# The last two tiles by halves of their columns, the stores in other parts, the last unit but one folded and turned in halves

### What is the reference?

```python
# x (32, 64, 1024) f32, wq (32, 1024, 1024) int32, weight (1024, 1024) f32
def reference(x, scale, wq, wscale, bq, bscale, zp, weight, bias):
    W = weight + einsum('i,ijk->jk', scale * wscale, wq) + dot(scale, zp)
    b = bias + einsum('i,ij->j', scale * bscale, bq) + dot(scale, zp)
    return x + einsum('bsi,oi->bso', x, W) + b
```

### What was edited?

The tiles 46 and 47 (of 0 to 47) of the small ones are loaded in halves of their columns: the first halves of both, then the second halves of both. VectorE works in the same order. TensorE adds and turns the last unit's first half before the last product begins, and its second half inside it, after a quarter and after half of the first 512 tokens' inner loop; of the second 512 tokens, half is done before the second half of the weights is waited for. For the last unit but one, the first transposes back of the unit before it stand ahead of the sum, the sum is folded and turned in halves, and the second half's turn and the second transposes back stand inside its product. The stores, before one of 896 columns for all tokens and then four of 128 columns, become seven.

```diff
--- before.py
+++ after.py
@@ -168,6 +171,8 @@
         BANKS = banks_of(BLOCKS)
         HALVES = halves_of(BLOCKS)
 
+        ADDED_BUT_ONE = HALVES + V
+
 
         first_free = TILES % BIG
         small_places = [(first_free, 0), ((first_free + 1) % BIG, 0), ((first_free + 1) % BIG, 1),
...
@@ -219,17 +224,18 @@
             return y[:, q * QT:(q + 1) * QT, OUT - H:OUT].rearrange("p (h t) o -> p t h o", h=2)
 
 
-        def last_added(s):
-            return turn[:, (V - 1 + s) % 2, 0:BANK // 2]
-
-        def last_folded(s):
+
+        def half_added(v, s):
+            return turn[:, (v + s) % 2, 0:BANK // 2]
+
+        def folded_half(s):
             return folded[:, 0, s * BANK // 2:(s + 1) * BANK // 2]
 
-        def last_w_turned(s):
-            return turn[:, 2 + (V - 1 + s) % 2, 0:BANK // 2].rearrange("k (j r c) -> k j r c", r=2, c=G)
-
-        def last_WT(s):
-            return unit_WT(V - 1)[:, s * KT // 2:(s + 1) * KT // 2, :].rearrange("k j (c r) -> k j r c", r=2)
+        def half_w_turned(v, s):
+            return turn[:, 2 + (v + s) % 2, 0:BANK // 2].rearrange("k (j r c) -> k j r c", r=2, c=G)
+
+        def half_WT(v, s):
+            return unit_WT(v)[:, s * KT // 2:(s + 1) * KT // 2, :].rearrange("k j (c r) -> k j r c", r=2)
 
         def unit_rows(v):
@@ -254,7 +260,7 @@
                 sp.dma_start(stage[0:P:F, :], weight[unit_rows(v), :].rearrange("(c r) k -> c (r k)", r=2)
                              ).then_inc(stage_loaded, 16)
 
-            for s in range(V * NF):
+            for s in range(V * NF - SPLIT):
                 v, i = s // NF, s % NF
 
                 sp.wait_ge(summed, TILES + s - RING + 1 if s >= RING else TILES - BIG + 1 + (s + 1) // 2)
@@ -269,13 +275,37 @@
                     load_stage(v + 1)
 
 
+            for h in range(2):
+                for s in range(V * NF - SPLIT, V * NF):
+                    if h == 0:
+                        sp.wait_ge(summed, TILES + s - RING + 1)
+                    rows = wq[s % NF:N:NF, unit_rows(V - 1), :].rearrange("a (c r) k -> r c a k", r=2)
+                    for r in range(2):
+                        sp.dma_start(half_of(small_tile(s), h)[:, r, :],
+                                     rows[r, :, :, h * (IN // 2):(h + 1) * (IN // 2)]
+                                     ).then_inc(half_loaded[s % NF - NF + SPLIT] if h else small_loaded[s % RING], 16)
+
+            def store(q, start, stop):
+                sp.dma_start(out_rows[:, q * QT:(q + 1) * QT, start:stop],
+                             y[:, q * QT:(q + 1) * QT, start:stop]).then_inc(stored, 16)
+
+
             sp.wait_ge(banks_free, BANKS + (V - 2) * PAIRS)
-            sp.dma_start(out_rows[:, :, 0:OUT - P], y[:, :, 0:OUT - P]).then_inc(stored, 16)
-            for q in range(Q):
-                sp.wait_ge(banks_free, BANKS + (V - 1) * PAIRS + q + 1)
-                sp.dma_start(out_rows[:, q * QT:(q + 1) * QT, OUT - P:],
-                             y[:, q * QT:(q + 1) * QT, OUT - P:]).then_inc(stored, 16)
-            sp.wait_ge(stored, 16 * (1 + Q))
+            store(2, 0, OUT - P)
+
+            sp.wait_ge(banks_free, BANKS + (V - 1) * PAIRS)
+            store(3, 0, OUT - H)
+            store(1, 0, OUT - H)
+
+            sp.wait_ge(banks_free, BANKS + (V - 1) * PAIRS + 1)
+            store(0, 0, OUT)
+            sp.wait_ge(banks_free, BANKS + (V - 1) * PAIRS + 2)
+            store(1, OUT - H, OUT)
+            sp.wait_ge(banks_free, BANKS + (V - 1) * PAIRS + 3)
+            store(2, OUT - P, OUT)
+            sp.wait_ge(banks_free, BANKS + (V - 1) * PAIRS + 4)
+            store(3, OUT - H, OUT)
+            sp.wait_ge(stored, 7 * 16)
 
         @block.gpsimd
         def _(pool):
@@ -360,7 +390,7 @@
                     nc.vector.scalar_tensor_tensor(out=block_W, in0=parted(big_tile(t)), scalar=coef_f[:, i:i + 1],
                                                    in1=block_W, op0=ALU.mult, op1=ALU.add).then_inc(summed, 1)
 
-            for s in range(V * NF - 1):
+            for s in range(V * NF - SPLIT):
                 v, i = s // NF, s % NF
                 part = W(v)
                 if i == 0:
@@ -379,17 +409,28 @@
                     in1=part if i else stage[:, :], op0=ALU.mult, op1=ALU.add).then_inc(summed, 1)
 
 
-            s = V * NF - 1
-            dve.wait_ge(w_added, HALVES + V - 1)
-            dve.wait_ge(small_loaded[s % RING], 16 * (s // RING + 1))
             for h in range(2):
-                nc.vector.tensor_scalar(half_of(last_product, h), half_of(small_tile(s), h),
-                                        coef_f[:, NF - 1:NF], None, ALU.mult).then_inc(last_multiplied, 1)
-
-            dve.wait_ge(w_added, HALVES + V + 1)
-            nc.vector.tensor_scalar(last_folded(1), last_added(1), zp_sum[:, 0:1], None, ALU.add).then_inc(half_folded, 1)
-            dve.wait_ge(w_turned, HALVES + V + 1)
-            nc.vector.tensor_copy(last_WT(1), last_w_turned(1)).then_inc(half_ready, 1)
+                for s in range(V * NF - SPLIT, V * NF):
+                    if h:
+                        dve.wait_ge(half_loaded[s % NF - NF + SPLIT], 2 * 16)
+                    else:
+                        dve.wait_ge(small_loaded[s % RING], 16 * (s // RING + 2))
+                    tile, c = half_of(small_tile(s), h), coef_f[:, s % NF:s % NF + 1]
+                    if s + 1 < V * NF:
+                        part = half_of(W(V - 1), h)
+                        dve.wait_ge(summed, TILES + V * NF - SPLIT)
+                        nc.vector.scalar_tensor_tensor(out=part, in0=tile, scalar=c, in1=part,
+                                                       op0=ALU.mult, op1=ALU.add).then_inc(half_summed, 1)
+                    else:
+
+                        dve.wait_ge(w_added, ADDED_BUT_ONE)
+                        nc.vector.tensor_scalar(half_of(last_product, h), tile, c, None,
+                                                ALU.mult).then_inc(last_multiplied, 1)
+
+            dve.wait_ge(w_added, ADDED_BUT_ONE + 2)
+            nc.vector.tensor_scalar(folded_half(1), half_added(V - 1, 1), zp_sum[:, 0:1], None, ALU.add).then_inc(half_folded, 1)
+            dve.wait_ge(w_turned, ADDED_BUT_ONE + 2)
+            nc.vector.tensor_copy(half_WT(V - 1, 1), half_w_turned(V - 1, 1)).then_inc(half_ready, 1)
 
             for q in range(Q):
                 dve.wait_ge(y_turned, BANKS + (V - 1) * PAIRS + q + 1)
@@ -500,33 +541,45 @@
                                              unit_yT(b)[:, t * P:(t + 1) * P], ident[:, :])
                 mm.then_inc(y_turned, 1)
 
-            def add_last():
-                v = V - 1
-                pe.wait_ge(w_folded, HALVES + v)
-                pe.wait_ge(summed, TILES + V * NF - 1)
-                for s in range(2):
-                    add_half(W(v), s, start=True, stop=False)
-                for s in range(2):
-                    pe.wait_ge(last_multiplied, s + 1)
-                    add_half(last_product, s, start=False, stop=True).then_inc(w_added, 1)
-
-            def add_half(of, s, start, stop):
+            def add_last(s):
+                pe.wait_ge(w_folded, ADDED_BUT_ONE)
+                pe.wait_ge(half_summed, s + 1)
+                add_half(V - 1, W(V - 1), s, start=True, stop=False)
+                pe.wait_ge(last_multiplied, s + 1)
+                add_half(V - 1, last_product, s, start=False, stop=True).then_inc(w_added, 1)
+
+            def add_half(v, of, s, start, stop):
                 for j in range(4):
                     rows = of[:, j % 2 * IN:(j % 2 + 1) * IN].rearrange("p (m h k) -> p h m k", h=2, k=P)
-                    mm = nc.tensor.matmul(last_added(s)[j * G:(j + 1) * G, :], fold[:, :],
+                    mm = nc.tensor.matmul(half_added(v, s)[j * G:(j + 1) * G, :], fold[:, :],
                                           rows[:, j // 2, 2 * s:2 * s + 2, :], start=start, stop=stop)
                 return mm
 
-            def turn_last():
+            def turn_half(v, s):
+                for m in range(2):
+                    mm = nc.tensor.transpose(turn[:, 2 + (v + s) % 2, m * P:(m + 1) * P],
+                                             folded_half(s)[:, m * P:(m + 1) * P], ident[:, :])
+                mm.then_inc(w_turned, 1)
+
+            def add_but_one():
+                v = V - 2
+                pe.wait_ge(summed, TILES + (v + 1) * NF)
+                pe.wait_ge(w_folded, HALVES + v)
                 for s in range(2):
-                    if s == 0:
-                        pe.wait_ge(w_folded, HALVES + V)
-                    else:
-                        pe.wait_ge(half_folded, 1)
-                    for m in range(2):
-                        mm = nc.tensor.transpose(turn[:, 2 + (V - 1 + s) % 2, m * P:(m + 1) * P],
-                                                 last_folded(s)[:, m * P:(m + 1) * P], ident[:, :])
-                    mm.then_inc(w_turned, 1)
```

(100 more changed lines are left out.)

### What did one profiled run look like?

How to read it: one execution, slowest core, us unless ns; L and a number is a source line. 1 busy time by engine, 2 the same in 40 slices (tenths; PEclk the granted TensorE clock), 3 DMA queues, 4 the chain that set the end, 5 groups by cost and what they waited for, 6 DMA issues and landing times.

```text
span 374.4 us, 3386 instructions
## 1 busy us (share of the span) xinstructions
PE 318.0 (85%) x1404; PEld 150.0 (40%) x1404; DVE 286.3 (76%) x111; ACT 78.2 (21%) x114; POOL 30.2 (8%) x30
## 2 busy tenths in 40 slices
PE   0980195599969996899959999999999999989996
PEld 0870192144424442344324443444433333333463
DVE  1104999598968799697959899999998989889701
ACT  1682000211122111302221112311212122121211
POOL 1000000004000300011000411000202020100000
PEclk9997555599999999899969999999999999999999
DMA  8999999999999999999999999999999999999995
GB/s 313 434 431 425 427 431 429 422 428 435 424 425 431 425 426 425 435 422 422 429 432 418 429 427 420 419 422 422 421 418 422 422 420 424 418 421 420 417 416 169
DMA packets 18601, 155.54 MB, mean 415 GB/s; under 512 B 1753, under 2 KB 3929, under 8 KB 6618
## 3 DMA queue, kind: packets, MB, share of 16 engines
q1 hardware_dynamic: 18288, 154.67, 98.7%
q10 hardware_dynamic: 298, 0.66, 0.4%
HBM read 146.94 MB, written 8.39 MB: 415 GB/s over the span
## 4 chain that ended last, share of the span: by engine, by line
DMA 59%; DVE 30%; PE 7%; issue 1%; POOL 1%; SPq 1%; DVEq 0%; ACT 0%; ACTq 0%
DMA ring<-_itok_Bx4096x_dram 56%; DVE y L360 14%; DVE ring L377 14%; PE acc L608 4%; DMA ring<-in_L_cond_weight_dram 3%; PE turn L449 2%; DVE y L355 1%; PE turn L516 1%; POOL ring L298 0%; SPq L240 0%; POOL ring L304 0%; SPq L246 0%; PE acc L595 0%; PE acc L499 0%; ACT wgt L732 0%
## 5 line engine op out<-in xcount | busy, mean ns | idle before, releaser
L360 DVE SCALAR_TENSOR_TENSOR y<-ring,coef_f,y 128x4096 f32<-128x4096 int32 x35 | 157.0, 4484 | 18.1 <-DMA ring<-_itok_Bx4096x_dram 17.4
L545 PE MATMUL acc<-xT,WT 128*128 128x512 f32 x320 | 140.3, 594 | 2.5 <-ACT WT L651 2.5
L377 DVE SCALAR_TENSOR_TENSOR ring<-ring,coef_f 128x2048 f32<-128x2048 int32 x47 | 110.5, 2354 | 9.3 <-DMA ring<-_itok_Bx4096x_dram 5.0
L545 PEld LDWEIGHTS acc<-xT,WT 128*128 128x128 f32 x320 | 59.6, 190 | 74.0 <-issue 74.0
L574 PE MATMUL acc<-xT,wgt 128*64 128x512 f32 x192 | 42.3, 595 | 0.3 <-ACT wgt L676 0.3
L659 ACT ACTIVATE yT<-acc,b_col 128x512 f32<-128x512 f32 x20 | 13.7, 687 | 127.1 <-PE acc L466 95.4
L355 DVE TENSOR_SCALAR y<-ring,coef_f 128x4096 f32<-128x4096 int32 x5 | 11.8, 2353 | 27.5 <-DMA ring<-_itok_Bx4096x_dram 14.5
L449 PE MATMUL turn<-y,fold 128*32 128x512 f32 x80 | 14.5, 860 | 19.1 <-DVE y L360 19.1
L296 POOL TENSOR_TENSOR wgt<-wgt,ident 128x128 f32<-128x128 f32 x5 | 15.0, 3000 | 193.7 <-DMA wgt<-in_L_cond_weight_dram 193.7
L574 PE MATMUL acc<-xT,WT 128*64 128x512 f32 x128 | 28.1, 594 | 0.0
L413 PE MATMUL turn<-ident,y 128*128 128x128 f32 x128 | 17.3, 293 | 10.7 <-DMA y<-in_x_dram 9.7
(11 more groups left out here) (71 smaller groups left out, 159.5 us busy)
## 6 DMA issues: line engine op xcount, KB each, us to landing
ring<-_itok_Bx4096x_dram SPq DMA_DIRECT2D x40, 2048.0 KB, 15.1
ring<-_itok_Bx4096x_dram SPq DMA_DIRECT2D x48, 1024.0 KB, 10.1
y<-in_x_dram SPq DMA_DIRECT2D x4, 2048.0 KB, 15.6
out_dram<-y SPq DMA_DIRECT2D x1, 7168.0 KB, 25.2
wgt<-in_L_cond_weight_dram SPq DMA_DIRECT2D x4, 512.0 KB, 15.7
ring<-in_L_cond_weight_dram SPq DMA_DIRECT2D x6, 256.0 KB, 10.1
out_dram<-y SPq DMA_DIRECT2D x4, 256.0 KB, 2.9
wgt<-in_L_cond_weight_dram ACTq DMA_DIRECT2D x1, 512.0 KB, 12.8
```

What stands on the lines that cost most here:

```text
L360: nc.vector.scalar_tensor_tensor(out=block_W, in0=parted(big_tile(t)), scalar=coef_f[:, i:i + 1], in1=block_W, op0=ALU.mult, op1=ALU.add). ...
L377: nc.vector.scalar_tensor_tensor(out=part, in0=small_tile(s), scalar=coef_f[:, i:i + 1], in1=part if i else stage[:, :], op0=ALU.mult, op1 ...
L545: mm = nc.tensor.matmul(acc[:, q, :], block_WT()[:, k, :], xT[:, k, q * BANK:(q + 1) * BANK], start=(k == 0), stop=(k == KT - 1))
```

### What were the times without the change?

| what | value |
|---|---|
| profiled execution | 376.25 us |
| its span | 374.4 us |
| busy: PE, DVE, ACT | 85%, 76%, 21% of the span |
| DMA over the span | 415 GB/s mean; read 146.94 MB, written 8.39 MB |
| chain that ended last | DMA 59%, DVE 30%, PE 7% |
| a sum of a small tile, L377 | 2354 ns mean |
| last two L377 sums of a tile | 346.29 to 351.10 us |
| last tile's two products, L386 | from 351.29 us, 1.42 us |
| half an eviction, L722 | 0.47 us |
| last copy into y, L396 | 371.00 us, 0.42 us |
| granted TensorE clock, 341.8 to 371 us | 1.00 |
| DMA, 355 to 359 us, and 367 to 371 us | 409 GB/s, 107 GB/s |

### What was expected?

Two limits meet: loads of wq, one 1 MB tile about every 2.4 us, and TensorE dense behind them. Gains of 1.1 and 1.3 us at product starts are mostly given back inside the products: 376.0 us, range 375.3 to 376.9.

### Faster or slower?

New time over old: 1.0014, so close to no change.

The changed kernel takes 376.56 us (median of 22 runs, 376.32 to 376.85), the kernel before 376.0 us (22 runs, 375.87 to 376.32): 0.14% slower, ratio 1.0014 with a 95% interval of 1.0008 to 1.0020. The profiled execution took 376.55 us, its span is 374.8 us instead of 374.4.

What follows compares the result with a forecast made beforehand.

Steps and rivals of the forecast that it cites:

- the sum: At the last product: start 1.3 us earlier, but deferred 1.07 us addition and 0.25 us turn inside; end 0.0 to 0.2 us earlier.
- the time from the last copy's end to the end of the span: At the end: last store needs about 2.9 us after the last copy, whether 256 KB or half of that.
- The product of the last unit but one would start near 335.9 us: Last unit but one: product starts at about 335.9 instead of 337.02, a gain of 1.1 us.
- the turn and the transposes back inside it would cost 0.7 us: Inside the 13.95 us product: 0.25 and 0.45 us of TensorE, so it ends about 0.4 us sooner.
- The last product would start near 353.5: Last product: starts near 353.5 instead of 354.8, 1.3 us earlier, half of the 2.15 us addition being put off.
- The deferred addition and turn would cost 1.07 + 0.25 us within the last product: Inside the last product: 1.07 us of addition and 0.25 us of turn, so it ends 0.0 to 0.2 us earlier.
- The stores would not be held, or if so the time would be 377.3: Store queue: ends near 371.5 to 372, ahead of the last landing; if the last store waits its turn, 377.3 us.
- its strongest way to slower: Stores: run dry longer after the first part, small packets drain slowly, last store waits its turn; 377.3 us.

### Why was the prediction off: right that the gains are given back, wrong on how much?

The cause of the 0.56 us is this: the addition and the turn of the last sum's second half were put inside the last product, where they took 1.74 us. With the old stores the kernel took 376.82 us; with the old stores and both halves added and turned before the product it took 375.64. Against the kernel before on the same chip that is 0.73 us slower and 0.51 us faster, so the deferral costs 1.24 us, and all the rest of the change without the new stores gains 0.51. Beside it stands a second limit of about the same height, the queue of the seven stores: with them and the unbroken product the kernel still took 376.55 us. Each of the two is enough for the loss, and only the kernel without both showed the gain.

The prediction was 376.0 us, set against 376.2, with a range of 375.3 to 376.9 and 0.58 on a change within 0.2%. The time, 376.56, lies in the range and within 0.2%, but on the slower side, and the forecast leant to the faster. That it lies in the range is partly luck: the sum had TensorE's last product end 0.0 to 0.2 us sooner, the last copy came 0.71 us later, and the time from the last copy's end to the end of the span, which the prediction had unchanged, was 0.31 us shorter.

1. *The product of the last unit but one would start near 335.9 us, and the turn and the transposes back inside it would cost 0.7 us.* It started at 335.85. Inside it, more was given back: with them it lasted from 335.85 to 350.76, 14.91 us against 13.95, so 0.96 and not 0.7. The turn took 0.37 us, the transposes back 0.44, and the product's own matmuls 14.11 instead of 13.95. So it ended 0.2 us sooner and not 0.4. With this unit done as before the kernel took 376.72 us, and by its trace the halves are worth 0.13 us.

2. *The last product would start near 353.5.* It started at 353.85. Before, turns and transposes back had filled the time in which ScalarE evicts the first weights. In the changed order the turn of the first half is the last thing ahead of the product, and TensorE stood idle for 0.47 us after it. The wait was moved into the open when the work that hid it was moved away.

3. *The deferred addition and turn would cost 1.07 + 0.25 us within the last product, which would still end 0.0 to 0.2 us sooner.* This is the step that failed most: it priced the work, and put the breaking up of the product at nothing. They cost 1.74 us: 8.80 us from the product's start to the first transposes back instead of 7.06 unbroken. Done in a row with the first half, the same work took 1.10 us (both additions 1.86 instead of one at 1.00, and one more turn at 0.24). The other 0.64 us belong neither to the work nor to a wait, for TensorE shows no idle time in this stretch. With two places more where the product is left and taken up again, the stretch took 9.39 us, 0.59 more, 0.3 per place, and the kernel 377.11 us. The Trainium skill, TensorEngine Tiling (Array Packing), Key Properties, says that a change of tiling mode drains TensorE. The trace fits that: product (128x64), addition (128x32) and turn (128x128) have different modes. It does not show whether the mode or the end of the pipelined stream costs the 0.3 us, and no run here broke the product without a change of mode.

4. *What the prediction did not ask: how long TensorE had waited for the second half.* There was hardly a wait for the deferral to hide: before, TensorE had sat idle for 0.28 us ahead of the last addition, and its 2.15 us ran densely while VectorE multiplied. Deferring brought the product's start forward by 0.38 us (353.85 instead of 354.23 with both halves done first) and cost 1.74 inside it: 1.36 us net. That is the whole difference of the last copy's start between the kernel that does both halves first, 370.35 us, and the changed one, 371.71; in the kernel before it was 371.00. The gain of the fastest kernel needed no deferral: its last product starts at 354.32 us instead of 354.88, of which 0.2 us came from the unit before it, and by its trace most of the rest from transposes back that stand ahead of the addition and fill the 0.28 us.

5. *The stores would not be held, or if so the time would be 377.3.* In the changed kernel they are not held: the last one takes 2.2 us from issue to landing, and from the last copy's end to the end of the span it is even 0.31 us less (2.67 and not 2.98), with a last store of 128 KB instead of 256, which the prediction denied; with the five old stores and the rest of the change it was 2.95. But the pause was real and larger than thought. After the first store of 1.8 MB nothing could be stored until the results of the last unit but one were in y, near 355 us; 0.97 MB were missing by 357. As long as TensorE ends late, nobody sees it. With TensorE 1.36 us earlier the last store took 3.5 us instead of 2.2, and with the new stores alone in the kernel before the time was 377.12 us against 376.15. That is the case that the prediction named as its strongest way to slower, with about its time, hidden here behind the slower product.

What stays open: why one DMA engine of the 16 is last. The windows show only that from 373 us on, with the second half done first and the new stores, a share of 0.07 is busy at 19 GB/s; no view names the engine, and neither the order nor the packet size of the stores was varied. So which feature of the seven stores makes the end longer, the pause, the order or the small packets, is not shown.

### What carries over to other kernels?

Before work is moved into a dense stretch of TensorE, ask how long TensorE waits for it now; here it was 0.28 us, and the move brought the product's start forward by 0.38 us and cost 1.74 us inside it. Price each place where a stream of matmuls is broken by another shape, here 0.3 us, besides the work itself, and see what used to fill the latency of the eviction just ahead. When an experiment that should help leaves the time where it was, compare where the engine's chain ends with where the span ends: here 1.36 us of gain was there in the chain and had been taken by the queue of the stores.

### What did the runs show that was not expected?

Leaving and resuming a product cost about 0.3 us of TensorE at the full clock: 0.32 us for each of two places in the last product, 0.30 for each of two more, and 0.28 for the one place in the product before it (0.96 us less 0.24 for a turn and 0.44 for the transposes back, as each took in a row of other work). That is as much as nearly three of the 64 matmul instructions that took 7.06 us unbroken, 0.11 us each.

The seven stores are as many bytes as the five, but in the two kernels with them whose last copy started by 370.74 us they ended with a share of 0.07 to 0.09, about one engine of 16, at some 20 GB/s, for 1.2 and 1.4 us. The kernel before shows the same share for a while too, at 22 GB/s, but that is over before the last store begins, so it costs nothing there:

```profile
369.25:369.75 0.50, 0.50 (x6) 0.14 (x2) 0.00 (x0) 0.00 (x0) 0.00 (x0) 1.00 0.07 22
```

Packets of 512 B and less also went slower as a whole: in the kernel before, the last stores ran at 285 GB/s with a DMA share of 1.01, in the changed kernel the last two at 230 GB/s with a share of 0.92, where the large stores ran at 416 to 431.

```profile
372.00:373.00 1.00, 0.00 (x0) 0.00 (x0) 0.00 (x0) 0.00 (x0) 0.00 (x0) 1.00 1.01 285
```

is the kernel before, and the changed one is

```profile
373.00:374.00 1.00, 0.00 (x0) 0.00 (x0) 0.00 (x0) 0.00 (x0) 0.00 (x0) 1.00 0.92 230
```

The Trainium skill, DMA: Bandwidth & Descriptors, Specifications, puts the least transfer for the full line rate at 512 B. The row of the kernel before, whose last stores are runs of 128 f32 or 512 B, does not bear that out: 285 GB/s with all engines busy, against 416 for the large store, whose runs are of 3584 B. The two differ in total size too, 256 KB against 7168 KB, which no run here separates.
